# Expert units of 128 rows, added to the output in memory by accumulating indirect transfers

**Trace summary.** The page is one execution under the profiler, slowest core; times in us unless marked ns, Lnnn a source line. Parts: engine busy times, 40 slices in busy tenths (PEclk is TensorE's granted clock), DMA queues, the critical chain, the costliest instruction groups (busy, mean ns, idle before and its releaser), DMA issues.

```text
span 1071.9 us, 34247 instructions
## 1 busy us (share of the span) xinstructions
PE 913.2 (85%) x12814; PEld 691.6 (65%) x12815; DVE 669.2 (62%) x1521; ACT 511.9 (48%) x844; POOL 185.7 (17%) x207
## 2 busy tenths in 40 slices
PE   3899999997998776996997999999779999999900
PEld 2799999994443232445786666676458888888800
DVE  3477776557546997997654666666735555555533
ACT  2233333335446995886555555565334444444300
POOL 1000000000000000000000244333663333333300
PEclk9899999998998999998999999999889999999955
DMA  9500000000000000000013233222242323223189
GB/s 214 139 0 0 0 0 3 0 1 2 0 1 0 1 0 0 1 0 1 2 40 114 77 115 92 81 81 81 79 114 70 102 83 99 80 86 101 50 190 280
DMA packets 42483, 63.71 MB, mean 59 GB/s; under 512 B 5422, under 2 KB 30403, under 8 KB 42438
## 3 DMA queue, kind: packets, MB, share of 16 engines
q1 hardware_dynamic: 34390, 42.32, 16.0%
q0 software_dynamic: 8048, 20.75, 5.2%
HBM read 38.12 MB, written 27.60 MB: 61 GB/s over the span
## 4 chain that ended last, share of the span: by engine, by line
PE 70%; DVE 7%; issue 7%; DMA 6%; ACT 5%; SPq 3%; POOL 1%; DVEq 1%; ACTq 0%; POOLq 0%
PE ps L591 10%; PE ps L842 10%; PE ps L859 9%; PE ps L514 9%; PE ps L530 8%; PE ps L617 6%; PE ps L675 4%; PE ps L769 3%; PE ps L733 3%; DMA xn<-in_x 2%; DVE maxes L1324 2%; DMA big<-pairs 2%; SPq L380 2%; PE ps L828 2%; DVE big L1344 2%
## 5 line engine op out<-in xcount | busy, mean ns | idle before, releaser
L591 PE MATMUL ps<-xh,wt_h 128*128 (+1 forms) x288 | 112.4, 390 | 29.6 <-DVE maxes L1324 22.2
L591 PE MATMUL ps<-xh,wt_l 128*128 (+1 forms) x288 | 112.0, 389 | 0.0
L842 PE MATMUL ps<-xl,big 128*128 128x256 f16 x936 | 110.7, 275 | 1.1 <-issue 0.7
L591 PE MATMUL ps<-xl,wt_h 128*128 (+1 forms) x288 | 111.6, 388 | 0.0
L1324 DVE TENSOR_REDUCE maxes<-big x72 | 87.7, 1220 | 35.5 <-ACT big L954 28.7
L859 PE MATMUL ps<-big,xl 128*128 x936 | 108.4, 273 | 0.0
L514 PEld LDWEIGHTS ps<-big 128*128 128x128 f16 x3072 | 95.0, 99 | 17.2 <-issue 17.2
L514 PE MATMUL ps<-big 128*128 128x64 f16 x3072 | 102.8, 194 | 3.4 <-issue 3.4
L530 PE MATMUL ps<-big 128*128 128x64 f16 x3072 | 102.9, 195 | 0.0
L473 POOL DMA_INDIRECT pairs<-tmp,wt_l x78 | 77.0, 987 | 145.2 <-DVE wt_l L1621 132.1
L842 PEld LDWEIGHTS ps<-xl,big 128*128 x936 | 89.8, 99 | 14.8 <-issue 2.8
(11 more groups left out here) (242 smaller groups left out, 1804.9 us busy)
## 6 DMA issues: line engine op xcount, KB each, us to landing
xh<-rows SPq DMA_DIRECT2D x39, 274.0 KB, 3.0
tmp<-in_L_ffn_rw SPq DMA_DIRECT2D x16, 512.0 KB, 4.2
big<-pairs SPq DMA_DIRECT2D x16, 512.0 KB, 17.4
out<-xn SPq DMA_DIRECT2D x16, 256.0 KB, 7.3
xn<-in_x SPq DMA_DIRECT2D x2, 1792.0 KB, 21.5
rows<-wt_l POOLq DMA_DIRECT2D x1, 1918.0 KB, 9.0
pairs<-tmp,wt_l POOLq DMA_INDIRECT x78, 2.9
big<-in_L_cond_Wx SPq DMA_DIRECT2D x1, 1024.0 KB, 8.0
```

Of the source, the lines that this page charges most:

```text
L591: mm = pe.matmul(o, w[:, piece, k * P:(k + 1) * P], r[x][:, k, :, :], start=n == 0, stop=n == 5)
L842: mm = pe.matmul(ps[:, 2 * (u % 2) + ht // 2, (ht % 2) * UROWS:(ht % 2 + 1) * UROWS], big16[:, ds(e * EXP + low * 1024 + k * H1 + ht * P, P)],
```

**Timings so far.**

| what | value |
|---|---|
| span of the profiled execution | 1071.9 us |
| median of 3 runs | 1074.12 us |
| first transposes of the unit stage begin | 788.32 us |
| last down product ends | 1013.23 us |
| TensorE busy, 860 to 960 us | 99.24 of 100 us, clock 1.00 of full |
| VectorE / ScalarE / GpSimd busy, same stretch | 55.66 / 46.49 / 34.37 us |
| bytes moved, same stretch | 90 GB/s, DMA share 0.30 |

**Computes.**

```python
x = x + _L0_ffn_ref(_L0_cond_ref(x, cond, ...), w_gate, w_up, w_down)
flat = _L1_cond_ref(x, cond, Wx, Wh, b).reshape(T, d)     # T = 4096, d = 256
topk_probs, topk_idx = top_k(softmax(flat @ router_w + router_b), 2)
weights = zeros.at[arange(T)[:, None], topk_idx].add(topk_probs)
shared_out = gelu(flat @ sw1 + sb1) @ sw2 + sb2           # 512 hidden
h1 = gelu(einsum('td,edh->teh', flat, rw1) + rb1)         # 8 experts
expert_out = einsum('teh,ehd->ted', h1, rw2) + rb2
x = x + shared_out + einsum('ted,te->td', expert_out, weights)
```

**Patch.** A unit has 128 rows instead of 256, so that there are 71 units in place of 39 (8192 rows, and up to 7 partly filled units). A row carries one destination instead of one per expert. `xn` is stored to the output in the superchunks, and GpSimd adds each unit's result rows there by an accumulating indirect transfer. Before it issues one, it waits until the transfers of all units before the first unit of the same expert have landed. Rows that are only padding go to rows behind the output proper. The buffer `pairs`, its read-back and the sums on VectorE are gone. The ring still has 4 buffers, now of half the size.

```diff
-HALVES = 2
+HALVES = 1
...
-ROW = 2 * D + 2 * 2 * SLOTS
+ROW = 2 * D + 2 * (SLOTS + 1)
...
+            def store_base(s):
+                sp.wait_ge(added, 2 * s + 3)
+                for tt in range(2):
+                    sp.dma_start(out_rows[tt, :, 4 * s:4 * s + 4, :],
+                                 xn[tt * N:(tt + 1) * N, 4 * s:4 * s + 4, :]).then_inc(d_base, 16)
+
...
+                if q >= 4:
+                    store_base(q - 4)
+
+            for s in range(SLOTS - 4, SUPERS):
+                store_base(s)
...
-            sp.wait_ge(u_down, UNITS)
-            sp.wait_ge(u_y, UNITS)
-            for u in range(RING):
-                sp.wait_ge(u_out[u], 16 * HALVES * (TURNS if u < LAST else TURNS - 1))
-            for s in range(SUPERS):
-                for tt in range(2):
-                    sp.dma_start(pairs[tt * N:(tt + 1) * N, s, :, :],
-                                 pairs_dram.rearrange("(n j tt two) d -> tt n j (two d)", tt=2, two=2, n=N)[
-                                     tt, :, 4 * s:4 * s + 4, :]).then_inc(d_super[s], 16)
-            for s in range(SUPERS):
-                sp.wait_ge(summed, 2 * s + 2)
-                for tt in range(2):
-                    sp.dma_start(out_dram.rearrange("n (j tt) d -> tt n j d", tt=2)[tt, :, 4 * s:4 * s + 4, :],
-                                 xn[tt * N:(tt + 1) * N, 4 * s:4 * s + 4, :]).then_inc(d_out, 16)
-            sp.wait_ge(d_out, 16 * 2 * SUPERS)
...
             def results(g, count):
                 for u in range(count):
-                    pool.wait_ge(u_y, RING * g + u + 1)
-                    pool.wait_ge(u_dst, RING * g + u + 1)
+                    i = RING * g + u
+                    pool.wait_ge(u_y, i + 1)
+                    pool.wait_ge(u_dst, i + 1)
+                    first = pool.value_load(unit_i[0:1, 2, ds(i, 1)], min_val=0, max_val=UNITS)
+                    for s in range(RING):
+                        pool.wait_ge(u_out[s], (first + (RING - 1 - s)) // RING * (16 * HALVES) + OUT0)
                     pool.sem_inc(result_go, 1)
                     for h in range(HALVES):
                         at = HALVES * u + h
-                        pool.indirect_dma_start(pairs_dram[:, :], bass.IndirectOffsetOnAxis(dst_i[:, at:at + 1], 0),
-                                                yr[u][:, h * D:(h + 1) * D], None, bounds_check=TOP_K * T * N - 1,
-                                                oob_is_err=False).then_inc(u_out[u], 16)
-
+                        pool.indirect_dma_start(out[:, :], bass.IndirectOffsetOnAxis(dst_i[:, at:at + 1], 0),
+                                                yr[u][:, h * D:(h + 1) * D], None,
+                                                bounds_check=T * N + RING * UROWS - 1,
+                                                oob_is_err=True, compute_op=ALU.add).then_inc(u_out[u], 16)
+
+            for u in range(RING):
+                pool.dma_start(out[T * N + u * UROWS:T * N + (u + 1) * UROWS, :].rearrange("(h p) d -> p h d", p=P),
+                               empty32[:, 0:D].unsqueeze(1).broadcast_to([P, HALVES, D])).then_inc(u_out[u], OUT0)
+            pool.wait_ge(table, TABLE_STEPS)
+            pool.wait_ge(d_base, 16 * 2 * SUPERS)
             with pool.Fori(0, TURNS - 1) as g:
                 results(g, RING)
             results(TURNS - 1, LAST)
+            for u in range(RING):
+                pool.wait_ge(u_out[u], OUT0 + 16 * HALVES * (TURNS if u < LAST else TURNS - 1))
...
-                act.activation(xrt[u % 2], ps[:, 4 + u % 2, :].bitcast(F16), ACT.Copy).then_inc(u_xt, 1)
+                act.activation(xrt[u % 2], ps[:, 4 + u % 2, :].bitcast(F16)[:, 0:XT], ACT.Copy).then_inc(u_xt, 1)
...
+                row(dve.tensor_copy(unit_i[:, 2, :], unit_f[:, 1, :]))
...
-                    cols = slice(b * 512, (b + 1) * 512)
+                    cols = slice(b * 2 * UROWS, (b + 1) * 2 * UROWS)
...
-                    dve.wait_ge(u_out[u], 16 * HALVES * g)
+                    dve.wait_ge(u_out[u], 16 * HALVES * g + OUT0)
                 for h in range(HALVES):
                     ins = dve.tensor_scalar(yr[u][:, h * D:(h + 1) * D], ps[:, 6 + u % 2, h * D:(h + 1) * D],
                                             xr32[u][:, h, ds(W_AT + e, 1)], None, ALU.mult)
                 ins.then_inc(u_y, 1)
-                dve.tensor_copy(dst_i[:, HALVES * u:HALVES * (u + 1)],
-                                xr32[u][:, :, ds(DST_AT + e, 1)].rearrange("p h a -> p (h a)")).then_inc(u_dst, 1)
+                dve.tensor_tensor(dst_i[:, HALVES * u:HALVES * (u + 1)],
+                                  xr32[u][:, :, DST_AT:DST_AT + 1].rearrange("p h a -> p (h a)"),
+                                  consts[:, K_TRASH + HALVES * u:K_TRASH + HALVES * (u + 1)], ALU.min).then_inc(u_dst, 1)
...
-            for s in range(SUPERS):
-                dve.wait_ge(d_super[s], 32)
-                for j in range(TOP_K):
-                    tiles = xn[:, 4 * s:4 * s + 4, :]
-                    dve.tensor_tensor(tiles, tiles, pairs[:, s, :, j * D:(j + 1) * D], ALU.add).then_inc(summed, 1)
-                    dve.wait_ge(summed, 2 * s + j + 1)
```

More of the change, by code:

```diff
@@ L64, with mixed_layers @@
 K_DST, K_LANE, K_BASE, K_UNIT = 0, TILES, TILES + HALVES, TILES + HALVES + E
-K_COLS = K_UNIT + UNITS
-def mixed_layers(nc, a, rows_dram, pairs_dram, out):
+K_TRASH = K_UNIT + UNITS
+K_COLS = K_TRASH + RING * HALVES
+def mixed_layers(nc, a, rows_dram, out):
     with ExitStack() as ctx:
@@ L207, in mixed_layers @@
         lg, zz, ee, rank = (spare[:, at:at + 4 * E].rearrange("p (t e) -> p t e", e=E) for at in range(384, 512, 4 * E))
-        unit_i = spare[:, 512:512 + 2 * UNITS].bitcast(I32).rearrange("p (i u) -> p i u", i=2)
+        unit_i = spare[:, 512:512 + 3 * UNITS].bitcast(I32).rearrange("p (i u) -> p i u", i=3)
         xr = [xh[:, u * HALVES * ROW:(u + 1) * HALVES * ROW].rearrange("p (h c) -> p h c", h=HALVES) for u in range(RING)]
@@ L220, in mixed_layers @@
         reached = tmp[:, 3328:3328 + UNITS * E].rearrange("p (i e) -> p i e", e=E)
-        pairs = big[:, 0:SUPERS * 2048].rearrange("p (s t c) -> p s t c", s=SUPERS, t=4)
-        d_x0, d_x1, d_cond, d_wx, d_wh, d_b, d_ffn, d_rnn, d_moe_small, d_out = (
-            sem(s) for s in ("d_x0", "d_x1", "d_cond", "d_wx", "d_wh", "d_b", "d_ffn", "d_rnn", "d_moe_small", "d_out"))
+        d_x0, d_x1, d_cond, d_wx, d_wh, d_b, d_ffn, d_rnn, d_moe_small, d_base = (
+            sem(s) for s in ("d_x0", "d_x1", "d_cond", "d_wx", "d_wh", "d_b", "d_ffn", "d_rnn", "d_moe_small", "d_base"))
         d_stage = [sem("d_stage1"), sem("d_stage2")]
@@ L256, in mixed_layers @@
         d_fill = [sem(f"d_fill{e}") for e in range(E)]
-        d_super = [sem(f"d_super{i}") for i in range(SUPERS)]
         placed_sum, row_ps, row_copied, row_tail, row_idx, filled = (
@@ L264, in mixed_layers @@
             sem(s) for s in ("u_tr", "u_xt", "u_up", "u_gelu", "u_hi", "u_lo", "u_down", "u_y", "u_dst"))
-        summed = sem("summed")
         up1, gelu, split_lo, down1, added = (
@@ L275, in mixed_layers @@
         ROUTE_STEPS = 19
-        TABLE_STEPS = 17
+        TABLE_STEPS = 16 + HALVES
+        OUT0 = 16
         (C_SH, C_IH, C_U, C_SG, C_IG, C_SGH, C_SG16, C_S2, C_F2, C_SU, C_ISU, C_FU, C_S3, C_F3, C_OUT,
@@ L289, in w0_parts @@
                     yield hv[:, :, c0:c1], lv[:, :, c0:c1], rv[:, :, c0:c1], scale * f
-        x_dram, out_dram = a["x"], out
+        x_dram = a["x"]
+        out_rows = out[0:T * N, :].rearrange("(n j tt) d -> tt n j d", tt=2, n=N)
         block = ctx.enter_context(nc.Block())
@@ L431, in _ @@
             pool.wait_ge(empty_made, 1)
-            pool.memset(empty32[:, DST_AT:DST_AT + SLOTS], NOWHERE).then_inc(empty_made, 1)
-            pool.memset(rows32[:, :, DST_AT + E:DST_AT + SLOTS], NOWHERE).then_inc(empty_made, 1)
-            pool.wait_ge(empty_made, 3)
+            pool.memset(empty32[:, DST_AT:DST_AT + 1], NOWHERE).then_inc(empty_made, 1)
+            pool.wait_ge(empty_made, 2)
             pool.dma_start(rows_dram.rearrange("(a p) c -> p a c", p=P)[:, E * REGION // P:, :],
@@ L860, in unit_down @@
                                            big16[:, ds(e * EXP + 2048 + wp * 1024 + ht * D, D)],
-                                           start=n == 0, stop=n >= 22, skip_group_check=True)
+                                           start=n == 0, stop=n >= 11 * HALVES, skip_group_check=True)
                             n += 1
@@ L1472, in weights @@
                     dve.wait_ge(d_rows, 16 + 128 * c)
-                    dve.wait_ge(empty_made, 3)
                     dve.tensor_copy(rows32[:, :, W_AT:W_AT + SLOTS], w9[:, :, :]).then_inc(row_tail, 1)
-                    dve.tensor_tensor(rows32[:, :, DST_AT:DST_AT + E], rank[:, :, :],
-                                      over_e(consts[:, ds(K_DST + 4 * c, 4)]), ALU.add).then_inc(row_tail, 1)
```

(14 more changed lines are left out.)

**After the run.** Run time went up by 7.4%.

| | before | after |
|---|---|---|
| median of 4 runs, us | 1073.76 | 1154.27 |
| ratio, 95% interval | | 1.0738 [1.0717, 1.0760] |
| span of the profiled execution, us | 1071.9 | 1153.3 |
| first transposes of the unit stage, us | 786.0 | 789.4 |
| last down product ends, us | 1015.8 | 1140.5 |

The stage is counted here from unit 0's transposes to the last down product of the trace's timeline. The two values given ahead of the prediction, 788.32 and 1013.23, belong to the pieces that lay on the chain, unit 1's transposes and the last down product but one. The start moved by 3.3 us, the stage grew by 121.3 and the end shrank by 43.3: together the 81.4 us between the two spans.

What follows compares the result with a forecast made beforehand. The prediction took the load's way through the ring of four, 4.5 us against a TensorE turn of 2.85, to bound the unit stage. It summed 1074 + 38 - 53 = 1059 us, between 1032 and 1086.

Steps and rivals of the forecast that it cites:

- +38 us for the unit stage: Unit stage: 71 units at 3.7 us a turn need 263 us, 38 more than the 225 us before.
- The step that failed: Unit stage: TensorE's work falls with the padding, half of 5.69 to 2.85 us a unit, 202 us for 71.
- The ring of 4: Unit stage: a load's way of 4.5 us exceeds a turn of 2.85, so one turn takes 3.7 us.
- near 1005 us if the loads hid: Unit stage: the case that the loads hid after all, with the whole kernel near 1005 us.
- The end: Behind the last down product: 58.7 us fall to about 6 for a scaling, one issue and one landing, minus 53 us.
- The start: Before the unit stage: stores of `xn` move into superchunks, off the path; no time was counted for them.
- The strongest way to slower: Unit stage: accumulating transfers, which also read the output, hold up loads on the same DMA engines by 1 us; 1095 us.

**Why the prediction was wrong.**

The forecast was 1059 us, faster; measured were 1154.27 us, 7.4% slower. It summed +38 us for the unit stage and -53 us for the end; the stage grew by 121.3 us (229.8 to 351.1), the end shrank by 43.3, and the start came 3.3 us later.

**The main cause: TensorE's issue does not halve with the columns.** An up product has 24 matmuls, whose weights lie in 16 blocks at addresses that hang on the unit's expert. TensorE works out each address with a register operation of 46 ns by the trace, 329 of them for 491 weight loads. With 256 columns the 24 matmuls last 2.62 us and hide this; with 128 columns they would last 1.34 us and take 2.28. With one address a unit for all 24, still in a register, the kernel took 1104.21 us instead of 1154.27; with addresses in the instruction, always those of one expert, 1101.81.

**The step that failed** is "half of 5.69 is 2.85 us a unit": it halved TensorE's turn because the array's work halves. With the waits for loads gone by a ring of 8, the turn was 4.41 us: transposes 0.22, then 0.37 without a matmul, up 2.28, a gap of 0.04, down 1.50. With the addresses and the read of the expert's number gone as well it was 2.87 us (0.22 + 1.34 + 1.31), and the kernel took 1016.49 us instead of 1129.90. The halved turn was right for the array and wrong for the instructions that feed it, which the forecast put at nothing. The rows that it read did not show them, since longer matmuls covered them; but the trace before lists them, 16 address operations of 46 ns in each up product and a read of the expert's number of 0.31 us. By an estimate from these two alone, 0.74 + 0.31 us that do not halve, the turn comes to 3.9 us instead of 2.85.

71 turns of 4.41 us make 313 of the stage's 351 us. Most of the rest lies in every fourth turn, where TensorE's loop starts anew and two experts' numbers are read (6.00 us from one up product to the next instead of 4.40), in waits for loads, and in stretches at the lower clock.

The Trainium skill, page "TensorE: Matmul & The Clock Gate", section "Wait — 56ns, not 53.3ns?", gives 55.6 ns from one matmul of 128 columns to the next at 2.4 GHz, by an estimate 1.33 us for 24. The run with all addresses in the instruction and a ring of 8 agrees, with 1.34 us at a granted clock of 1.00; the changed kernel does not, with 95 ns a matmul (2.28 / 24).

**The ring of 4: right as a mechanism, but not the limit here.** The forecast had 4.5 us from a down product's end to the landing of the load that it releases, and with it a turn of 3.7 us. With TensorE's turn at 2.87 us the way was 4.6 to 5.0 us and the turn 3.91, the kernel at 1081.86 us. In the changed kernel TensorE's own 4.41 us covers most of this way. The ring of 8 gained 24 us there, with the granted clock at 1.00 instead of 0.93 from 860 to 960 us; but only some 7 us of it were waits for loads. Some 13 us were TensorE's own issue, above all at the start of its loop, which comes half as often with a ring of 8, and 8 us were busy time of down products, fewer of which fell into stretches at the lower clock; the up products took 2 us more. A figure beside the forecast, near 1005 us if the loads hid, comes to 998 by its own terms (1074 - 23 - 53).

**The end: right in direction, 10 us too large.** The forecast was 53 us less, by 58.7 us to about 6 for a scaling, one issue and one landing; measured were 43.3 less, 56.1 to 12.8. Some 2.6 us of this is where the last down product was read, since the chain passed through the last but one. The term that the forecast left out is GpSimd's drain, 4.16 us between the last landing and the end; before, the drain took 9.72 us but began at 1018.1, under the read-back. The rest lies in front of the last transfer: 1.1 us until an earlier transfer's landing let the next one be issued, in which the scaling was done too, 1.3 us of GpSimd's own instructions, and one transfer more, 1.84 us with its gap. With plain writes the end was 13.1 us: they landed sooner, but the drain took 6.94 us.

**The start: put at nothing.** The forecast had the stores of `xn` off the path. In the chain after, the issues of the last two, 0.60 and 0.62 us on SyncE, stand before the first loads, and the first transposes came 3.3 us later. Profiles of kernels with these stores have them at 787.0 to 790.8 us, of the two without at 785.4 and 786.0, so that the size is uncertain.

**The strongest way to slower was the wrong one.** It was that accumulating transfers hold up the loads. With plain writes the kernel took 1150.68 us, 3.6 less and not clear of noise; with units of 256 rows and accumulation it took 1043.43, 3% less than before; with units of 128 rows and the old buffer of pairs 1188.93. Accumulation wins, the smaller unit loses more.

What stays open: how much time the read of the expert's number on TensorE costs by itself. Taking away this read and the down product's addresses together gained 20 us (1101.81 to 1081.86) where the up product's were gone. The gap that stood before the up products, 35.9 us in the stage, went with it; in part the waits for loads, which grew, took its place.

**What to carry to other kernels.**

When a tile is halved, halve only what grows with its columns: count matmuls, address operations and register reads per tile, and compare their issue time with the array's time after the change. A busy engine with no gaps does not show in its chain of waits how close behind its sequencer follows: what takes 2.28 us with 128 columns was invisible under 2.62 us of matmuls. The view of the matmul's line lists its register operations, though, before anything is changed. Changing the size of a ring can change how often a loop starts; count that too. And test the parts of a combined change apart: adding results in memory with the old tile, two waits moved, took 1037.29 us against 1073.76 before, while the whole change lost 7%.

**What was not expected of the hardware.**

- Matmuls at addresses in a register run as fast as those with addresses in the instruction, as long as the address is not worked out anew: 1104.21 against 1101.81 us. With 16 new addresses for 24 matmuls the pace is 95 ns a matmul instead of 56.
- The loop's start on TensorE, with two reads of an expert's number, made a turn 6.00 us long instead of 4.40. With neither reads nor addresses to work out, and a ring of 8, no such turn is left: all but the first two and the last are 2.87 us.
- An accumulating indirect transfer of 128 rows of 1 KB keeps GpSimd busy for 1.58 us by the profile, the plain one in the same place for 1.03. The kernel's time differed by 3.6 us, which is not clear of noise.
- GpSimd ends with a drain, 4.16 us long in the changed kernel, 6.94 with plain writes and 9.72 before. Behind the last landing it counts in full; what sets its length, no run shows.
